# Barriers around the softmax stage taken out, its opening and the next FFN's opening moved into the end of the stage before

## The edit

The two barriers around the softmax stage go. SBUF is laid out anew, so that the opening buffers of the softmax stage lie where the first FFN has finished reading, and the second FFN's weights where the softmax stage has. Eight of the 16 row tiles are transposed and multiplied between the last two down projections of the first FFN, six after the last, and two inside the first projections, whose order changes (keys and queries of the first three column blocks first). The weights of the second FFN are fetched from unit 28 on; its opening tile is normalised in unit 30, quantised in unit 31, and its first two chunks run before the last eight halves of the output projection. The row statistics of the output projection keep mean and variance for each tile, and the Newton steps are made for four tiles at once.

```diff
     sync_attn_a(sp, m)
     barrier(sp, m, 1)
     sync_ffn(sp, m, 0)
+    sync_attn_b(sp, m)
+    sync_ffn(sp, m, 1)
     barrier(sp, m, 2)
-    sync_attn_b(sp, m)
-    barrier(sp, m, 3)
-    sync_ffn(sp, m, 1)
-    barrier(sp, m, 4)
...
+    if rep == 0:
+        for t in range(2):
+            sp.dma_start(out=m.fXI[t][:], in_=xin[t]).then_inc(S["g_xi%d" % t], 16)
+        for nch in range(6):
+            lo, hi = nch * 4, min(nch * 4 + 4, NI)
+            sp.dma_start(out=WG[:, lo:hi], in_=wg_r[:, lo:hi]).then_inc(S["g_wg%d" % nch], 16)
+            sp.dma_start(out=WU[:, lo:hi], in_=wu_r[:, lo:hi]).then_inc(S["g_wu%d" % nch], 16)
+    else:
+        sp.wait_ge(S["b_pv"], 512)
+        for nch in range(4, 6):
+            lo, hi = nch * 4, min(nch * 4 + 4, NI)
+            sp.dma_start(out=WU[:, lo:hi], in_=wu_r[:, lo:hi]).then_inc(S["g_wu%d" % nch], 16)
+        for n in range(12, NT):
+            sync_store_b(sp, m, n)
+        sp.wait_ge(S["b_wop"], 32)
...
+        if rep == 0 and s == 16:
+            sp.wait_ge(S["g_gu"], 96)
+            sync_load_xn(sp, m, range(0, 4))
+            for name in ("ropec", "ropes"):
+                sp.dma_start(out=m.CST[name][:], in_=m.consts_d[name]).then_inc(S["b_tab"], 16)
...
+                if t >= 14:
+                    sync_load_xn(sp, m, range(4, 10) if t == 14 else range(10, 16))
...
+    sp.wait_ge(S["b_qk"], 64)
+    sp.wait_ge(S["b_s"], 16 * 28)
+    sp.wait_ge(S["b_pv"], 16 * 24)
+    for nch in range(6):
+        lo, hi = nch * 4, min(nch * 4 + 4, NI)
+        sp.dma_start(out=WG[:, lo:hi], in_=wg_r[:, lo:hi]).then_inc(S["g_wg%d" % nch], 16)
+        if nch < 4:
+            sp.dma_start(out=WU[:, lo:hi], in_=wu_r[:, lo:hi]).then_inc(S["g_wu%d" % nch], 16)
+    for n in range(12):
+        sync_store_b(sp, m, n)
+        sp.wait_ge(S["b_st"], n + 1)
+        sp.wait_ge(S["b_xo%d" % (n % 4)], 16 * (n // 4 + 1))
+        sp.dma_start(out=m.bXR[n % 4][:], in_=xin[n + 4]).then_inc(S["b_xr%d" % (n % 4)], 16)
+        if n < 2:
...
+    po.wait_ge(S["g_gu"], 96)
     load_values(0)
     load_pair(0)
+    load_pair(1)
+    load_values(1)
     for i in range(2):
+        if i:
+            po.wait_ge(S["g_dn"], 32)
         po.memset(m.bV[i][:].rearrange("p (n q) -> p n q", q=192)[:, :, 64:128], 1.0).then_inc(S["b_ms"], 1)
         po.wait_ge(S["b_ms"], i + 1)
-    load_pair(1)
-    load_values(1)
+    po.wait_ge(S["g_xnb"], 16)
+    po.wait_ge(S["g_xo0"], 16 * 8)
+    po.wait_ge(S["g_xo1"], 16 * 8)
+    po.wait_ge(S["g_xnbo0"], 16 * 8)
+    po.wait_ge(S["g_xnbo1"], 16 * 8)
     po.dma_start(out=m.bWO[:].rearrange("p (c q) -> p c q", q=D),
...
+    if rep:
+        pe.wait_ge(S["b_exp"], 512)
+    tx(0, 3 if rep else 7)
+    if rep:
+        for k in range(21, 24):
...
+                if rep and s == 0 and nch == 1:
+                    for k in range(24, 32):
+                        soft.out_proj(k)
...
+        if rep == 0 and s == 16:
+            pe.wait_ge(S["g_h"], 96)
+            soft.tiles(0, 8)
...
+    def tiles(self, lo, hi):
+
+        pe, S = self.pe, self.m.S
+        self.tx(lo)
+        for n in range(lo, hi):
+            if n + 1 < hi:
+                self.tx(n + 1)
+            pe.wait_ge(S["b_txe"], n + 1)
+            if n >= 2:
+                pe.wait_ge(S["b_ve"], n - 1)
+            self.values(n, 2 + n % 2, 0, 8)
+
+
+def pe_attn_b(pe, m, soft):
+    S = m.S
+    soft.tiles(8, 14)
+    pe.wait_ge(S["g_res"], 32)
+    pe.wait_ge(S["g_hqT"], 48)
+    soft.proj(0, 4, 0, 8)
     for j in range(8):
+        if j == 3:
+            soft.tiles(14, 15)
+        if j == 5:
+            soft.tiles(15, 16)
         if j + 1 < 8:
             if j >= 3:
                 pe.wait_ge(S["b_qk"], j - 2)
-            proj(j + 1, 4 + (j + 1) % 4, 0, 8)
-        rotate(j, 4 + j % 4)
+            soft.proj(j + 1, 4 + (j + 1) % 4, 0, 8)
+        soft.rotate(j, 4 + j % 4)
...
+        if s == 16 * 30 + 12:
+            act_ffn_norm(ac, m, 1, 0)
...
+def inv_sqrt(v, m, own, y, var):
+
+    n = 4 if y.shape[1] == 4 else 1
+    w, t = m.BST[:, 48:48 + n], m.BST[:, 52:52 + n]
+    own.mark(v.tensor_scalar(out=w, in0=var, scalar1=LN_EPS, scalar2=None, op0=ALU.add))
     own.sync()
-    own.mark(v.bn_aggr(out=m.BST[:, 12:14], in_=m.BST[:, 0:12].rearrange("p (c s) -> p c s", s=6)))
-    own.sync()
-    var, y, t, u = (m.BST[:, k:k + 1] for k in (15, 14, 16, 17))
-    own.mark(v.tensor_scalar(out=var, in0=m.BST[:, 13:14], scalar1=LN_EPS, scalar2=None, op0=ALU.add))
-    own.sync()
-    own.mark(v.tensor_scalar(out=y.bitcast(I32), in0=var.bitcast(I32), scalar1=-0.5, scalar2=1597463007.0,
+    own.mark(v.tensor_scalar(out=y.bitcast(I32), in0=w.bitcast(I32), scalar1=-0.5, scalar2=1597463007.0,
                              op0=ALU.mult, op1=ALU.add))
     own.sync()
     for _ in range(3):
-        own.mark(v.scalar_tensor_tensor(out=t, in0=y, scalar=var, in1=y, op0=ALU.mult, op1=ALU.mult))
-        own.sync()
-        own.mark(v.tensor_scalar(out=u, in0=t, scalar1=-0.5, scalar2=1.5, op0=ALU.mult, op1=ALU.add))
-        own.sync()
-        own.mark(v.tensor_tensor(out=y, in0=y, in1=u, op=ALU.mult))
-        own.sync()
+        own.mark(v.tensor_tensor(out=t, in0=y, in1=y, op=ALU.mult))
+        own.sync()
+        own.mark(v.scalar_tensor_tensor(out=t, in0=t, scalar=-0.5, in1=w, op0=ALU.mult, op1=ALU.mult))
+        own.sync()
+        own.mark(v.scalar_tensor_tensor(out=y, in0=t, scalar=1.5, in1=y, op0=ALU.add, op1=ALU.mult))
+        own.sync()
+
+
+def row_stats(v, m, own, x, out):
+
+    for j in range(2):
+        i = v.bn_stats(out=m.BST[:, 32 + 6 * j:38 + 6 * j], in_=x[:, j * 512:(j + 1) * 512])
+    own.mark(i)
+    own.sync()
+    own.mark(v.bn_aggr(out=out, in_=m.BST[:, 32:44].rearrange("p (c s) -> p c s", s=6)))
+    own.sync()
 
...
+def dve_ffn(v, m, rep, ffn, soft):
+    S = m.S
+    T0 = 16 * rep
+    if rep == 0:
+        ffn.xq(0)
     for s in range(18):
...
+            if rep and s == 0:
+                for k in range(24, 32):
+                    soft.resid(k)
+                soft.norms(3)
...
+                if s == 16:
+                    for n in range(8):
+                        soft.values_out(n, 2 + n % 2)
...
-            row_stats(v, m, own, m.bXR[n % 4])
-            v.tensor_copy(out=m.STAT[:, 48 + n:49 + n], in_=m.BST[:, 14:15])
-            v.scalar_tensor_tensor(out=m.NMR[:, n:n + 1], in0=m.BST[:, 12:13], scalar=-1.0, in1=m.BST[:, 14:15],
-                                   op0=ALU.mult, op1=ALU.mult).then_inc(S["b_st"], 1)
-            v.wait_ge(S["b_st"], n + 1)
-
-    for n in range(NT):
-        values_out(n, n % 4)
+            row_stats(v, m, own, m.bXR[n % 4], m.BST[:, 2 * n:2 * n + 2])
+            if n % 4 < 3:
+                v.tensor_copy(out=m.NMR[:, n:n + 1], in_=m.BST[:, 2 * n:2 * n + 1]).then_inc(S["b_st"], 1)
+
+    def norms(self, g):
+
+        v, m, own = self.v, self.m, self.own
+        S = m.S
+        y = m.STAT[:, 48 + 4 * g:52 + 4 * g]
+        inv_sqrt(v, m, own, y, m.BST[:, 8 * g + 1:8 * g + 8:2])
+        v.wait_ge(S["g_ln"], 16)
+        v.scalar_tensor_tensor(out=m.NMR[:, 4 * g:4 * g + 4], in0=m.BST[:, 8 * g:8 * g + 8:2], scalar=-1.0, in1=y,
+                               op0=ALU.mult, op1=ALU.mult).then_inc(S["b_st"], 1)
+
+
...
     for u in range(32):
         w, x = unit_work(u), value_work(u)
         if u and unit_work(u - 1) is not None:
-            turned(unit_work(u - 1) + 1, 7)
+            soft.turned(unit_work(u - 1) + 1, 7)
         if u:
-            take(u - 1)
+            soft.take(u - 1)
         if w is not None:
-            turn(w, 6)
+            soft.turn(w, 6)
         if x is not None:
-            values_out(x, 7)
+            soft.values_out(x, 7)
+        if u:
+            soft.normalise(u - 1)
         for i in range(2, 5):
             for k in wo_at(u, i):
-                resid(k)
-        if u:
-            normalise(u - 1)
+                soft.resid(k)
+        if u >= 30:
+            soft.norms(u - 30)
+        if u == 31:
+            ffn.xq(16)
         if w is not None:
-            turned(w, 6)
-            turn(w + 1, 7)
+            soft.turned(w, 6)
+            soft.turn(w + 1, 7)
         if x is not None:
-            values_out(x + 1, 6)
+            soft.values_out(x + 1, 6)
         for i in range(11, 16):
             for k in wo_at(u, i):
-                resid(k)
+                soft.resid(k)
+    soft.take(31)
     for k in range(21, 24):
-        if k == 21:
-            take(31)
-        resid(k)
-    normalise(31)
-    for k in range(24, 32):
-        resid(k)
+        soft.resid(k)
+    soft.normalise(31)
+    soft.norms(2)
```

More of the change, by code:

```diff
@@ L194, in __init__ @@
         self.bWK = [at("b_wk%d" % i, 1024, BF16) for i in range(2)]
[L195 to L198, removed]
         self.bRA = [at("b_ra%d" % i, 512, BF16) for i in range(2)]
         self.bRB = [at("b_rb%d" % i, 512, BF16) for i in range(2)]
+        assert place[0] == base + 16 * II
```

(170 more changed lines are left out.)

246 lines of the change are left out of this document (133 added, 113 removed).

## What the kernel has to compute

```python
def reference(...):                      # cut
    x = L0_attn_a_out                    # (8, 2048, 1024)
    x = x + attn_a(layernorm(x), W_write, W_read, W_beta, decay)   # gated delta rule, chunked
    x = x + ffn(layernorm(x), w_gate, w_up, w_down)
    x = x + attn_b(layernorm(x), Wqkv, Wo)
    x = x + ffn(layernorm(x), w_gate, w_up, w_down)
    return x

def ffn(x, w_gate, w_up, w_down):        # inner size 2816
    # both sides of every product are rounded to FP4 in blocks of 16
    h = silu(fp4_linear(x, w_gate)) * fp4_linear(x, w_up)
    return fp4_linear(h, w_down)

def attn_b(x, Wqkv, Wo):                 # 16 heads of 64, rotary embedding
    q, k, v = split(x @ Wqkv)
    q, k = rope(q), rope(k)
    return softmax(q @ k.T / 8) @ v @ Wo
```

## Where the time went without the edit

| | |
|---|---|
| median of 3 runs | 2597.35 us |
| profiled execution | 2596.94 us, span 2595.1 us |
| PE busy | 2131.4 us (82%) |
| VectorE (DVE) busy | 1778.2 us (69%) |
| ScalarE (ACT) busy | 1198.7 us (46%) |
| chain that ended last | PE 59%, DVE 19%, issue 10%, DMA 4%, ACT 3%, SPq 3% |
| PE busy, 1240 to 1260 us / 1260 to 1280 us | 5.72 us / 8.44 us of 20 |
| PE busy, 2043 to 2060 us / 2080 to 2110 us | 1.75 us of 17 / 10.56 us of 30 |

### One profiled run, no edit

The page is one execution under the profiler, slowest core; times in us unless marked ns, Lnnn a source line. Parts: engine busy times, 40 slices in busy tenths (PEclk is TensorE's granted clock), DMA queues, the critical chain, the costliest instruction groups (busy, mean ns, idle before and its releaser), DMA issues.

```text
span 2595.1 us, 39202 instructions; the slowest of 8 cores (2586.5 to 2595.1 us)
## 1 busy us (share of the span) xinstructions
PE 2131.4 (82%) x13174; PEld 1066.2 (41%) x13304; DVE 1778.2 (69%) x2435; ACT 1198.7 (46%) x1413; POOL 220.9 (9%) x125
## 2 busy tenths in 40 slices
PE   2567767777459999998599999999985559999998
PEld 1355445555224555554333333333221225555554
DVE  6899898998337888887145655656566436677775
ACT  3466666666212222221258888888842012222221
POOL 1233323332000000000100000000000000000000
PEclk9889898888689999999799999999998679999999
DMA  7433233332460112111720100000023551111111
GB/s 176 118 99 118 98 108 107 105 97 88 150 205 29 60 63 74 61 50 49 154 58 9 17 1 9 9 9 1 1 86 110 179 178 38 61 49 49 50 41 49
DMA packets 86977, 195.57 MB, mean 75 GB/s; under 512 B 23544, under 2 KB 29048, under 8 KB 86784
## 3 DMA queue, kind: packets, MB, share of 16 engines
q1 hardware_dynamic: 62576, 180.45, 20.6%
q0 software_dynamic: 24208, 12.61, 4.0%
HBM read 150.57 MB, written 55.05 MB: 79 GB/s over the span
## 4 chain that ended last, share of the span: by engine, by line
PE 59%; DVE 19%; issue 10%; DMA 4%; ACT 3%; SPq 3%; DVEq 1%; ACTq 0%; POOLq 0%
PE PS L854 22%; PE PS L870 11%; PE PS L944 6%; PE PS L958 5%; PE PS L925 4%; PE PS L961 4%; DVE a_qd L1370 4%; DVE a_st L1359 2%; PE PS L913 2%; DVE qcol L1349 2%; DVE a_st L1362 2%; PE PS L836 2%; SPq L403 1%; PE PS L975 1%; DVE qcol L1356 1%
## 5 line engine op out<-in xcount | busy, mean ns | idle before, releaser
L854 PE MATMUL PS<-f_wg,f_xqt 128*128 128x512 bf16 (+1 forms) x1536 | 551.8, 367 | 55.4 <-ACT f_xqt L1226 38.0
L1277 ACT ACTIVATE b_p<-PS 128x1024 bf16<-128x1024 f32 x512 | 512.5, 1025 | 148.5 <-PE PS L944 145.9
L854 PE MATMUL PS<-f_wu,f_xqt 128*128 128x512 bf16 (+1 forms) x1536 | 549.8, 367 | 0.0
L1244 ACT ACTIVATE f_sil<-PS 128x512 bf16<-128x512 f32 x192 | 107.8, 561 | 482.4 <-PE PS L854 482.4
L1608 DVE TENSOR_TENSOR f_h<-PS,f_sil 128x512 bf16<-128x512 f32 x192 | 124.2, 647 | 279.4 <-ACT f_sil L1244 260.6
L870 PE MATMUL PS<-f_wdn,f_hqt 128*128 128x512 bf16 x1408 | 310.4, 380 | 4.8 <-ACT f_hqt L1235 4.8
L854 PEld LDWEIGHTS PS<-f_wg,f_xqt 128*128 128x128 bf16 x1536 | 151.8, 99 | 214.8 <-issue 69.4
L854 PEld LDWEIGHTS PS<-f_wu,f_xqt 128*128 128x128 bf16 x1536 | 151.8, 99 | 154.5 <-issue 9.1
L1235 ACT COPY f_hqt<-PS 128x1024 bf16<-128x1024 bf16 (+1 forms) x96 | 86.8, 942 | 274.6 <-PE PS L836 274.5
L944 PE MATMUL PS<-b_qt,b_kt 64*128 64x512 bf16 x1024 | 201.6, 390 | 8.5 <-ACT b_p L1277 5.5
L870 PEld LDWEIGHTS PS<-f_wdn,f_hqt 128*128 128x128 bf16 x1408 | 136.5, 98 | 165.3 <-issue 7.2
(11 more groups left out here) (176 smaller groups left out, 3303.7 us busy)
## 6 DMA issues: line engine op xcount, KB each, us to landing
a_st<-wg SPq DMA_DIRECT2D x22, 512.0 KB, 5.0
a_st<-wu SPq DMA_DIRECT2D x22, 512.0 KB, 3.8
f_wdn<-wdq_scr SPq DMA_DIRECT2D x4, 2816.0 KB, 24.6
f_wg<-wgq_scr SPq DMA_DIRECT2D x10, 1024.0 KB, 17.5
f_wu<-wuq_scr SPq DMA_DIRECT2D x10, 1024.0 KB, 17.4
a_x<-x SPq DMA_DIRECT2D x16, 512.0 KB, 4.7
xa_scr<-a_x SPq DMA_DIRECT2D x16, 512.0 KB, 4.2
a_st<-wd SPq DMA_DIRECT2D x16, 512.0 KB, 4.0
```

What stands on the lines that cost most here:

```text
L854: i = pe.matmul(m.bankf(b + w, ncols), m.fXQT[:, kc * 128:(kc + 1) * 128], W[:].rearrange("p (r q) -> p r q", q=D)[:, 4 * nch:4 * nch + nc ...
L1244: ac.activation(out=m.fSIL[:, (nch % 2) * 512:(nch % 2) * 512 + ncols], in_=m.bankf(2 * (nch % 2), ncols), func=AF.Silu).then_inc(S["g_sil ...
L1277: ac.activation(out=m.bP[s % 8][:], in_=m.pairf(2 * (s % 2)), func=AF.Exp, scale=0.125).then_inc(S["b_exp"], 1)
```

## On the chip

New time over old: 0.9633, so faster.

The changed kernel took 2501.27 us (median of 4 runs, 2500.12 to 2502.22); its ratio to the kernel before is 0.9633, with a 95% interval of 0.9617 to 0.965, which is 95 us off 2597.35 us.

What follows compares the result with a forecast made beforehand. The prediction took two joints as the bound: 80 us without useful exponentials, then VectorE's pace and late FFN weights. Its terms, 24 + 25 + 68 = 117 us off 2597, gave 2480 us, between 2458 and 2512.

Steps and rivals of the forecast that it cites:

- three parts: Softmax opening, two score units with output projection, way into the second FFN: 24, 25 and 68 us won, 117 in all.
- second joint: From last score unit to second FFN tile's matmuls: 50 us instead of 118, as weights load beside the exponentials; 68 us won.
- first joint: From the first FFN's last residual to the first exponentials, 80 us before: exponentials start near 1299, 24 us won.
- eight early row tiles: Ahead of the last down projection on TensorE: evictions behind tile 14's norm on VectorE hold it back some 17 us.
- Six row tiles: After the last down projection, before the first projections: six more tiles take about 14 us.
- chain of projections: First projections, rotations and evictions before the first exponentials: 20 us, with two row tiles inside it.
- units of the output projection: Last two of 16 score units, 80.6 us before, VectorE setting the pace: grouped Newton steps and normalising first win 25 us.
- saving per row tile: Output projection statistics on VectorE: eight in the two units save about 3.5 us each, 28 in all.
- normalising first: In the two units, normalisation ahead of the residuals frees TensorE's order for some 8 us.
- way to no gain: Early tiles and opening quantisation delay stage ends, clock falls, late weight chunks: 2590 us; within 2% had chance 0.03.

## Afterwards

### Why the prediction was right in its direction and 22 us too hopeful in its sum

Forecast were 2480 us (2458 to 2512); measured were 2501.27 us. The direction, the range and the order of the parts held. 95 us were won where 117 were counted, and each of the three parts came out short. The largest miss is at the second joint: the forecast took the way from the last unit of scores to the second FFN tile for 50 us and had no term for the third tile's input rows, which stand in the queue behind the down weights and hold TensorE for 13.0 us.

**The main cause.** The time went from the joint between the softmax stage and the second FFN, where 118.1 us lay between the last unit of scores and the matmuls of the FFN's second row tile; now 60.7 us do, which is 57 of the 96 us in the span. Its largest part is the early fetch of the FFN's gate and up weights: with that fetch alone made late again, the ratio to the kernel before rose from 0.9633 to 0.9717 (22 us), TensorE waited up to 23.8 us for weights, and the stretch took 88.4 us, 27.7 more. With the opening tile late too, the kernel took 2533.58 us, 33 us over the changed one by the ratios; by the traces the late tile added under 4 us to the stretch. The second largest part is VectorE's: with the Newton steps (the inverse root of the variance) made for each row tile again the ratio was 0.9719 (22 us), spread over the last units and the tail. With all of this and the order of the normalisation undone, so that little more than the first joint was left, a single run took 2564.19 us, 34 us under the best of the kernel before; its trace gives 15 of them to the first joint and 9.5 to an earlier issue of the weights, 5.7 of which are the last statistics and the third barrier that they no longer stand behind.

**The first joint, forecast 24 us, measured 17.** The forecast said that eight early row tiles hold the last down projection back by some 17 us, as their evictions stand on VectorE behind the norm of row tile 14. Size and reason held: by the trace it started at 1247.2 instead of 1232.3 on a core that was 3.4 us ahead, 18.3 us, and TensorE waited 6.5 us for such an eviction. Then it waited 1.6 us for rows, which the forecast did not name. The step that failed was the stretch behind it. Six row tiles were put at 14 us, but from the last residual to the first projection it was 20.0 us (1257.0 to 1277.0), as the rows of the last four of them were asked for only behind the last norm, which ended at 1263.5, and landed at 1267.8. The chain of projections, put at 20 us with two row tiles inside, took 25.8 (1277.0 to 1302.8). The terms as they were written add up to 1294.3 (1243.3 + 17 + 14 + 20), and the forecast gave 1299, so it kept some 5 us that it put down to nothing; with the 3.4 us that this core was ahead added, the exponentials started at 1306.1.

The forecast took the early tiles for the means of the gain. With them put behind the last down projection again the kernel took 2492.27 us, 9 us less. Ahead of the down projection they wait for the eviction and the rows, and the down projection waits with them; behind it they follow one another at about 1.4 us each, the first two in time in which the last norm is not yet done. So the gain of this joint must lie in what else changed there (the missing barrier, the early loads, the two tiles inside the projections); no run undoes these one by one, and how it is shared among them stays open.

**The units of the output projection, forecast 25 us, measured 15.** A unit is a head pair by 512 queries, with output projection mixed in. The saving per row tile was put too small rather than too large: 4.0 us each (5.87 to 1.88) where about 3.5 were counted. The step that failed was the pace: the forecast let the two units shrink by all that VectorE saves, to about 28 us each. TensorE is busy for 29.2 and 29.4 us in a unit of 32.8, as it carries 13.8 us of output projection (eight halves of 1.73 us) besides the scores, and most of the rest is one wait of some 3.5 us for the normalisation at the unit's opening; with 29.9 busy us in a unit of 40.3 that floor could be read before the change. With the Newton steps back, units grew by 3 to 5 us for 14 us of added VectorE work, which fits the same floor from the other side. The 8 us that the forecast gave to normalising first were never measured alone: with the Newton steps back the two units took 74.3 us, and with the second joint and the normalisation also as before, 76.0. Another 4.9 us were won earlier, up to unit 29, which the forecast set to zero; with the Newton steps back 2.9 of them were gone.

**The second joint, forecast 68 us, measured 57.** The forecast counted 50 us from the last unit to the second tile's matmuls, measured were 60.7. The term that was missing is one transfer: the input rows of the third tile were asked for behind 5.6 MB of down weights and took 22.2 us to land, and in ScalarE's order the eviction of the second tile's transposed rows stands behind the normalisation of the third. TensorE waited 13.0 us for that. With this one transfer asked for ahead of the down weights the kernel took 2490.01 us, 10 us less by the ratios, and 2.4 us of the wait were left. The kernel before had the same wait behind the same weights (27.9 us for those rows), and the forecast read it as part of the weights' fetch, which the change takes away; the down weights, however, stayed where they were. By the Trainium skill, page "DMA: Bandwidth & Descriptors", section "Queues, rings and completion order", the descriptors of one issuing engine's ring are taken in ring order on each DMA engine; the trace agrees, with 22.2 us for 512 KB behind the weights and 3.4 us for the quickest of such transfers.

**Where the 22 us went.** 6.8 at the first joint, 10.1 in the two units, 10.6 at the second joint, and 1.3 in a slightly longer rest, less 4.9 that came unforeseen up to unit 29 and 3.4 by which the profiled core was ahead at the start: 20.5, the gap between 117 and the span's 96.5. The median of the runs fell by 95 us, hence 22.

The way to no gain that the forecast named, early work that stands in an engine's order and holds up the end of its stage, is real at the first joint. It cost 9 us, not the whole gain.

### What to carry to other kernels

When a barrier goes, follow each transfer that the next stage's second and third steps need, not only the first one's: a small load behind a large one in the same queue is the new barrier. Before crediting a saving on one engine, read the busy time of the others in the same stretch; it is the floor. Work moved into an earlier stage can cost time, as the eight row tiles did here, so compare the waits at the new place with those at the old one.

### What the runs showed of the hardware

The same eight matmuls of 512 columns of the output projection take 1.73 us in the flow of a unit and 3.57 us right after TensorE had stood nearly idle for 3.5 us behind the normalisation and a residual (both in the changed kernel, at 1903.6 and at 1925.5 us). The granted clock (third value from the end) was 1.00 in the first stretch and 0.50 in the second, which is the upper level, 2.4 GHz, and the lower, 1.2 GHz:

```profile
1903.50:1905.30 1.80, 1.80 (x11) 0.68 (x8) 0.00 (x0) 0.81 (x1) 0.00 (x0) 1.00 0.33 132
1925.40:1929.10 3.70, 3.65 (x10) 1.15 (x10) 2.34 (x5) 0.00 (x0) 0.00 (x0) 0.50 0.39 147
```

By the Trainium skill, page "TensorE: Matmul & The Clock Gate", section "Part 1: The HAM clock gate (the "warmup" mystery)", "the default state is throttled, and activity releases the throttle"; the trace agrees, since the slow eight follow a gap. A wait can thus cost 1.8 us more than its length.

With the gate and up weights asked for only after the last residual, an issue of a weight transfer held the SyncE queue for 0.4 us when nothing stood ahead of it (1983.5 us) and for up to 6.5 us when several MB did (1991.1 us), so that 12 issues of gate and up weights took 28 us there.
